# Twelve x buffers, with the stores and the q, k, v weights in GpSimd's queue

**Trace summary.** How to read it: one execution, slowest core, us unless ns; L and a number is a source line. 1 busy time by engine, 2 the same in 40 slices (tenths; PEclk the granted TensorE clock), 3 DMA queues, 4 the chain that set the end, 5 groups by cost and what they waited for, 6 DMA issues and landing times.

```text
span 3033.8 us, 48980 instructions; the slowest of 8 cores (2954.3 to 3033.8 us)
## 1 busy us (share of the span) xinstructions
PE 2722.2 (90%) x18950; PEld 1785.0 (59%) x18950; DVE 776.8 (26%) x1676; ACT 662.3 (22%) x1206; POOL 669.0 (22%) x584
## 2 busy tenths in 40 slices
PE   2588999999999989995999859996799999997997
PEld 1343444444444457763777637774577777765775
DVE  2454112223221112221222212221222222222222
ACT  2532111122111112221222212221122222221221
POOL 0000000000000014331433314332333334323331
PEclk9889999999999999997999979998899999998999
DMA  8859444334437684379434884368644774477443
GB/s 190 249 164 160 93 109 104 95 79 98 104 95 134 117 224 78 71 144 190 87 77 71 146 189 87 75 93 197 132 82 92 126 141 84 72 143 145 81 67 62
DMA packets 97920, 360.56 MB, mean 119 GB/s; under 512 B 40208, under 2 KB 40464, under 8 KB 87184
## 3 DMA queue, kind: packets, MB, share of 16 engines
q0 software_dynamic: 72384, 280.91, 49.7%
q1 hardware_dynamic: 25312, 76.52, 8.1%
HBM read 1022.90 MB, written 150.73 MB: 387 GB/s over the span
## 4 chain that ended last, share of the span: by engine, by line
PE 75%; DMA 19%; issue 2%; POOL 1%; ACT 1%; SPq 1%; DVE 1%; DVEq 0%; POOLq 0%; ACTq 0%
PE pheap L602 30%; PE pheap L621 15%; PE pheap L539 15%; DMA out<-heap 14%; PE pheap L557 10%; DMA heap<-x 5%; PE pheap L584 2%; PE pheap L409 1%; PE pheap L473 1%; PE pheap L514 1%; PE pheap L523 1%; POOL heap L394 1%; SPq L260 0%; ACT heap L632 0%; DMA heap<-down_d,heap 0%
## 5 line engine op out<-in xcount | busy, mean ns | idle before, releaser
L602 PE MATMUL pheap<-heap 128*128 128x256 bf16 x10112 | 1146.0, 276 | 166.5 <-DVE heap L840 161.7
L602 PEld LDWEIGHTS pheap<-heap 128*128 128x128 bf16 x10112 | 1001.5, 99 | 314.9 <-issue 169.9
L621 PE MATMUL pheap<-heap 128*128 128x512 bf16 x2528 | 560.3, 380 | 6.7 <-DMA heap<-down_d,heap 6.7
L840 DVE TENSOR_TENSOR heap<-pheap,heap 128x256 bf16<-128x256 f32 x632 | 267.3, 425 | 855.2 <-ACT heap L723 855.2
L539 PE MATMUL pheap<-heap 128*128 128x512 bf16 x2048 | 447.8, 379 | 0.0
L352 POOL DMA_INDIRECT out<-heap x158 | 251.3, 1591 | 815.8 <-DMA out<-heap 711.3
L723 ACT ACTIVATE heap<-pheap 128x256 bf16<-128x256 f32 x632 | 241.5, 384 | 852.2 <-PE pheap L602 852.2
L621 PEld LDWEIGHTS pheap<-heap 128*128 128x128 bf16 x2528 | 244.5, 98 | 287.8 <-issue 9.2
L539 PEld LDWEIGHTS pheap<-heap 128*128 128x128 bf16 x2048 | 200.2, 98 | 237.3
L557 PE MATMUL pheap<-heap 128*128 128x512 bf16 x1536 | 332.8, 379 | 0.0
L850 DVE TENSOR_SCALAR heap<-pheap,heap 128x512 f32<-128x512 f32 x158 | 118.7, 751 | 586.6 <-PE pheap L621 368.2
(11 more groups left out here) (132 smaller groups left out, 1002.5 us busy)
## 6 DMA issues: line engine op xcount, KB each, us to landing
heap<-x SPq DMA_DIRECT2D x64, 512.0 KB, 5.9
down_d<-downw POOLq DMA_DIRECT2D x16, 2048.0 KB, 17.3
out<-heap SPq DMA_DIRECT2D x32, 512.0 KB, 2.9
xn_d<-heap SPq DMA_DIRECT2D x33, 256.0 KB, 5.8
xt_d<-heap SPq DMA_DIRECT2D x8, 1024.0 KB, 8.2
heap<-xt_d SPq DMA_DIRECT2D x8, 1024.0 KB, 8.7
heap<-shg POOLq DMA_DIRECT2D x2, 2048.0 KB, 24.6
heap<-shu POOLq DMA_DIRECT2D x2, 2048.0 KB, 28.7
```

What stands on the lines that cost most here:

```text
L602: mm = t.matmul(bank(ft % 2, MT, MT * i), ww[:, c * FF + ft * P:c * FF + (ft + 1) * P], xT[j % 2][:, c * MT:(c + 1) * MT], start=(c == 0), ...
L621: mm = t.matmul(bank(b + half), gp[j % 2][:, f * MT + a * P:f * MT + (a + 1) * P], wd[:, f * D + half * 512:f * D + half * 512 + 512], sta ...
L840: TT(gp[j % 2][:, ft * MT:(ft + 1) * MT], bank(ft % 2, MT, MT), gf[n % 2][:, 0:MT], ALU.mult).then_inc(s_gp, 1)
```

**Starting point.**

- time, median of three runs: 3083.2 us
- profiled execution, its own time: 3035.33 us
- its span (slowest of 8 cores): 3033.8 us
- TensorE busy: 2722.2 us, 90%
- VectorE, ScalarE, GpSimd busy: 26%, 22%, 22%
- chain that ended last: PE 75%, DMA 19%
- loads of x in that chain: DMA heap<-x, 5%

**Reference program.**

```python
xn = _layernorm(x, axis=-1)                       # x: (8, 4096, 1024) f32
q, k, v = (split_heads(xn @ W.T, 16) for W in (Wq, Wk, Wv))
z = softmax(einsum('byq,byk->bkq', q, k) / sqrt(64))
attn = merge_heads(einsum('byz,bvy->bvz', z, v)) @ Wo.T
topk_idx, tw = route(xn)                          # sigmoid(xn @ router_w.T), 2 of 4 groups, 4 of 16 experts
h, u = xn @ gate_w[e], xn @ up_w[e]
routed = sum_e combine[:, e] * ((silu(h) * u) @ down_w[e])
sh = silu(xn @ sh_gate_w) * (xn @ sh_up_w) @ sh_down_w
return x + attn + routed + sh
```

**Change tried.** There are twelve buffers for x rows instead of four; the eight new ones lie where hsb and gsb are written later. SyncE's first loop issues loads of x alone. GpSimd now issues the stores of each group, and the loads of the q, k and v weights follow the stores of groups 2, 4 and 6. The two buffers xs of turned tiles stay as they are.

```diff
-        xr = [cf(WORK + 4 * KB * i, D) for i in range(4)]
+        xr = [cf(o + 4 * KB * i, D) for o in (WORK, 88 * KB, 136 * KB) for i in range(4)]
+        NXR = len(xr)
...
-        s_x = sems("x_loaded", 4)
+        s_x = sems("x_loaded", NXR)
...
-                def group_out(g):
-                    s.wait_ge(s_xn, 4 * g + 4)
-                    for i in range(4 * g, 4 * g + 4):
-                        s.dma_start(xn_d[i * P:(i + 1) * P, 0:D // 2], xn[i].bitcast(U32)).then_inc(s_xnd, 16)
-                    s.wait_ge(s_xte, 4 * g + 4)
-                    s.dma_start(xt_d[g], xs[g % 2]).then_inc(s_xts[g % 2], 16)
-
                 for i in range(NT):
-                    if i >= 4:
-                        s.wait_ge(s_xn, i - 3)
-                    s.dma_start(xr[i % 4], x[i * P:(i + 1) * P, :]).then_inc(s_x[i % 4], 16)
-                    if i % 4 == 3 and i >= 7:
-                        group_out((i - 7) // 4)
-                group_out(NT // 4 - 1)
+                    if i >= NXR:
+                        s.wait_ge(s_xn, i - NXR + 1)
+                    s.dma_start(xr[i % NXR], x[i * P:(i + 1) * P, :]).then_inc(s_x[i % NXR], 16)
...
                 g.dma_start(rws, rwT).then_inc(s_rw, 16)
-                g.dma_start(wk_s, wkT).then_inc(s_wk, 16)
-                g.dma_start(wq_s, wqT).then_inc(s_wq, 16)
-                g.dma_start(wv_s, wv).then_inc(s_wv, 16)
+                for k in range(NT // 4):
+                    g.wait_ge(s_xn, 4 * k + 4)
+                    for i in range(4 * k, 4 * k + 4):
+                        g.dma_start(xn_d[i * P:(i + 1) * P, 0:D // 2], xn[i].bitcast(U32)).then_inc(s_xnd, 16)
+                    g.wait_ge(s_xte, 4 * k + 4)
+                    g.dma_start(xt_d[k], xs[k % 2]).then_inc(s_xts[k % 2], 16)
+                    if k == 2:
+                        g.dma_start(wq_s, wqT).then_inc(s_wq, 16)
+                    if k == 4:
+                        g.dma_start(wk_s, wkT).then_inc(s_wk, 16)
+                    if k == 6:
+                        g.dma_start(wv_s, wv).then_inc(s_wv, 16)
                 g.wait_ge(s_grB, 1)
                 g.wait_ge(s_xnd, 16 * NT)
                 g.dma_start(wo_s, woT).then_inc(s_wo, 16)
```

More of the change, by code:

```diff
@@ L631, in norm @@
                     a.wait_ge(s_rstd, i + 1)
-                    a.activation(xn[i], xr[i % 4], AF.Identity, bias=nm[:, i:i + 1],
+                    a.activation(xn[i], xr[i % NXR], AF.Identity, bias=nm[:, i:i + 1],
                                  scale=rs[:, i:i + 1]).then_inc(s_xn, 1)
@@ L744, in stats @@
                 def stats(i):
-                    v.wait_ge(s_x[i % 4], 16 * (i // 4 + 1))
-                    xb = xr[i % 4]
+                    v.wait_ge(s_x[i % NXR], 16 * (i // NXR + 1))
+                    xb = xr[i % NXR]
                     b = bst[i % 2]
```

**Forecast.** Transfers bound the first stage: 95 us for x and stores, 27 us for two weights, 4 us start, 12 us last tiles, about 138 us, 37 us less; 3083 - 37 = 3046, taken as 3036 us, range 2992 to 3085.

**Outcome.** The edit saved 1.3% of the run time.

The changed kernel takes 3009.27 us (median), its ratio to the kernel before is 0.9866 with a 95% interval of 0.9829 to 0.9903: about 41 us (30 to 52) less, 1.3%. The profiled execution took 3005.64 us, its span is 3003.9 us (core 6).

What follows compares the result with a forecast made beforehand.

Steps and rivals of the forecast that it cites:

- transfers as the limit: First stage: with the waits for x removed, transfers set the end; compute alone would end it near 107 us.
- added up 138 us: First stage's end: 95 us x and stores, 27 us two weights, 4 us start, 12 us last four tiles; 37 us less.
- the last wait: First stage, two buffers for turned tiles: the last group's eviction waits for the store of group 5; 12 us follow.
- all later work moves forward by as much: Behind the stage: work depends on the second Gram pass and TensorE, so it moves forward by the same 37 us.
- The predicted 3036 us: Whole kernel: 3083 - 37 = 3046 us, taken as 3036 us, range 2992 to 3085.
- Another 10 us: Whole kernel: 3036 taken instead of 3046 us, since x may overlap more closely with compute than a plain sum allows.
- the cadence of 16 us for a group: First stage before: each group of four loads 16.2 us after the last, because SyncE issues loads behind a group's stores.
- 27 us of transfers for the q and k weights: First stage: two casting weights, 13 us for each 2.1 MB at about 158 GB/s, pass before its end.
- The rival, stores held back behind weights: First stage: q and k weights hold back stores 25 us each; end near 175 us, time 3085 us; no separate chance.

**Why the prediction was right.**

**The main cause.** The change makes the kernel 41 us (30 to 52) faster because twelve x buffers and late weights together take away the waits for x in the first stage. VectorE's wait for x fell from 89.5 to 8.4 us, the 16 DMA engines went from 82% busy over 175 us to 100% over 136 us, and on the mean of the cores the stage ends at 135.2 instead of 172.7 us. Neither does it without the other. Late weights with four buffers gave 8.5 us, because the loop then stopped for 23 us behind a weight; twelve buffers with the stores by GpSimd but the weights at the start gave 17.6 us, because the fourth tile was again awaited for 47.78 us. Together they give 37.5 us, 11.4 us more than the sum of the two: the run-ahead is what the late weights need in order to hide, and here it was not built up while a weight stood in front of it. The stores' move to GpSimd is the smaller part: with twelve buffers, late weights and the stores left with SyncE, 27.6 of the 37.5 us came. What the buffers give entirely by themselves was not measured.

**The end of the stage.** The prediction named transfers as the limit after the change and added up 138 us, a gain of 37 us. Measured: 135.2 us and 37.5 us, with the DMA engines full. It also named the last wait: the turned tiles of the last group need the buffer of group 5 (counted from 0), whose store the sum has land at 126 us, and 12 us of loop follow. In the chain that store is the last wait, issued at 109.95 us and landed 14.32 us later, at 124.27 us, and the stage ends 11 us behind it. That step holds in its mechanism as well as in its number.

**The gain reaches the end.** It was held that all later work moves forward by as much. The last of the shared expert's gate and up products start 37.7 us earlier, and the time falls by 41 us within an interval of 30 to 52. That holds for this change. It is not exact: with the weights put back at the start, the stage gained 17.6 us and the time only 0.6 to 15 us. There too the shared expert's last gate and up products came 17.2 us earlier (1030.0 us), so the rest is lost behind them; what takes it is open.

**The level.** The predicted 3036 us are above the measured 3009.27 us, though the gain was foreseen well. The 37 us were taken from 3083.2 us, the middle of three times between 3053.16 and 3263.07 us. Beside the other experiments the kernel before had medians of 3048.8 and 3054.0 us; 37 us less than that is 3012 to 3017 us. Another 10 us were taken off because x might overlap more closely with compute than the sum says; the stage shows no such gain beyond the 37 us.

**What stands before a load.** The prediction put the cadence of 16 us for a group before the change down to the stores that SyncE issues ahead of the next load. This step is wrong. With the stores moved to GpSimd but four buffers, the stage ended at 162.6 us; with the stores by SyncE and the same four buffers and late weights, at 164.2 us. Not the place of the stores but the depth held x back: with four buffers a load can't start until its buffer's last tile is normalised, and the wait for it was then 8 us and more in the kernel before, 21 to 24 us beside a weight. Only at twelve buffers did the stores' queue matter: 145.0 us by SyncE, 135.2 us by GpSimd. Even there it was not x that came late (VectorE waited 8.1 us for it with the stores by SyncE) but the stores: ScalarE waited 33.7 us for them, 23.3 us with the change.

**The price of the weights.** The sum charged 27 us of transfers for the q and k weights. Put behind all stores they gave back 16.0 us of the stage. This does not measure the charge, because the limit changes with it: without them the DMA engines are busy only 83% of the stage, and the loop of 3.1 us a tile, which starts at 12.6 us, sets the end at 119.2 us. No run shows the 27 us by themselves; what is shown is that the sum with them comes out within 3 us.

**The rival, stores held back behind weights.** The prediction's case for no gain was that the q and k weights hold back the stores for 25 us each, TensorE stands still and the stage ends near 175 us again. The wait happens. ScalarE's timeline after the change (start us, us, engine, line, operation, and the idle time before it with its releaser):

```profile
98.43 1.01 ACT L640 COPY heap<-pheap 128x1024 bf16<-128x1024 bf16 x1 [17.38 <-DMA xt_d<-heap]
```

This eviction needs the buffer of the fourth group's turned tiles, whose store was issued at 67.34 us, 12 us behind the q weights in the same queue, and landed 31 us later; TensorE is busy for 1.88 us between 80 and 100 us. The DMA engines are at 0.99 in that stretch, so the stage did not go back to 175 us but ended on the sum of its transfers, two weights among them. The wait was not free, though: with the three weights behind all stores, ScalarE's waits for stores fell from 23.3 to 6.9 us, and the stage ended 16.0 us earlier. The Trainium skill (DMA: Bandwidth & Descriptors, Queues, rings and completion order, and Two DMAs through the same engine are not ordered) says that each DMA engine takes turns between the queues that have work, and starts the entries of one queue in order. The trace agrees with that: the store behind a weight in one queue took 31 us, where the first store, with no weight ahead, took 15.87 us and the quickest of the eight 10.5 us. It does not prove that the shared queue is the reason: with the stores in SyncE's queue and the weights in GpSimd's, a store issued 2 us after the q weights took 32.70 us.

**What to carry to other kernels.**

Give a load that feeds a loop enough buffers to outlast the longest burst that shares its transfers: here a cast weight held x back for 23 us, which four tiles of 3.1 us could not bridge and twelve could. Then keep bursts away from the moment at which that run-ahead is built up, and, where their data is needed late, behind the stores that free a double buffer: that took 16.0 us more off this stage. A full DMA share in a stretch explains why it can't be shorter with these transfers in it; ask next which of the transfers could run later.

**What the runs showed of the hardware.**

With twelve x buffers and the stores by SyncE, one issue of a store on SyncE itself took long:

```profile
52.55 14.53 SPq L263 DMA_DIRECT2D xt_d<-heap  x1
```

That row is from SyncE's timeline; the same issue took 0.39 us at 27.06 us, before the q weights, issued at 50.66 us, shared the engines. By that row a sequencer can be held at the issue, without waiting for any semaphore, and the loads behind it with it. The Trainium skill (Trainium Kernel Development and Optimization, Key Constraints) says that issuing from several engines saves only the sequencer's issue time. Here moving the stores to another queue was worth 9.8 us of the stage with twelve buffers, and the waits that grew without it were those for stores to land. The 14.53 us of issue are part of the 32.70 us of that store, so the runs do not tell how much of the 9.8 us is issue time, as the page has it, and how much is the order within one queue.
